# Graph network of four layers on 200,000 edges: the order of scan, placing and marking on VectorE, and the picks of layer 3

**Profiler page.** How to read it: one execution, slowest core, us unless ns; L and a number is a source line. 1 busy time by engine, 2 the same in 40 slices (tenths; PEclk the granted TensorE clock), 3 DMA queues, 4 the chain that set the end, 5 groups by cost and what they waited for, 6 DMA issues and landing times.

```text
span 7710.7 us, 88311 instructions
## 1 busy us (share of the span) xinstructions
PE 6434.2 (83%) x29581; PEld 5018.9 (65%) x29581; DVE 5475.6 (71%) x6526; ACT 2257.0 (29%) x5060; POOL 5715.9 (74%) x5990
## 2 busy tenths in 40 slices
PE   0799999999789999999579999999309999999995
PEld 0577777777567777777457777777306666666664
DVE  6587777787767777777777777777546777777773
ACT  5133333333312222222310000000005555555552
POOL 7777777777677777777767777777777777777776
PEclk9999999999879999999779999999759999999996
DMA  8366666666533333333223333333225555555552
GB/s 324 91 152 150 150 152 150 150 153 150 132 71 83 83 83 83 83 84 84 64 58 74 75 76 74 75 74 74 54 43 134 140 140 140 140 139 141 139 139 80
DMA packets 1078223, 863.66 MB, mean 112 GB/s; under 512 B 583026, under 2 KB 881908, under 8 KB 1077652
## 3 DMA queue, kind: packets, MB, share of 16 engines
q1 hardware_dynamic: 868736, 647.39, 29.5%
q0 software_dynamic: 192944, 168.16, 14.8%
q10 hardware_dynamic: 16100, 42.46, 1.4%
HBM read 491.74 MB, written 365.68 MB: 111 GB/s over the span
## 4 chain that ended last, share of the span: by engine, by line
POOL 47%; issue 16%; PE 7%; DVE 3%; DMA 1%; ACT 0%; POOLq 0%; DVEq 0%
POOL G L695 41%; PE pOdd L931 4%; POOL R_hidden L716 2%; POOL R L716 2%; POOL first_rows L656 1%; PE pRows L931 1%; DVE onehot L1343 1%; DVE S L1392 1%; DMA G<-table,idx 1%; PE pOdd L923 0%; DVE G L1355 0%; PE pEven L1033 0%; ACT G L842 0%; PE pT L1019 0%; PE pEven L1040 0%
## 5 line engine op out<-in xcount | busy, mean ns | idle before, releaser
L695 POOL DMA_INDIRECT G<-table,idx x2796 | 2645.0, 946 | 895.5 <-issue 794.5
L695 POOL DMA_INDIRECT G<-table,e_dst x2497 | 2368.4, 948 | 796.4 <-issue 755.0
L1278 DVE TENSOR_TENSOR_SCAN K<-mask_f,K,pT 48x512 f32<-48x512 bf16 x782 | 1005.5, 1286 | 889.7 <-PE pT L1019 756.2
L931 PE MATMUL pOdd<-h_high,onehot 128*128 128x480 f32 (+1 forms) x3880 | 1519.6, 392 | 0.0
L931 PE MATMUL pOdd<-h_low,onehot 128*128 128x480 f32 (+1 forms) x3880 | 1490.6, 384 | 0.0
L931 PE MATMUL pRows<-h_high,onehot 128*128 128x480 f32 (+1 forms) x2430 | 952.3, 392 | 4.1 <-DVE h_low L1131 4.1
L931 PE MATMUL pRows<-h_low,onehot 128*128 128x480 f32 (+1 forms) x2430 | 920.1, 379 | 0.0
L813 ACT ACTIVATE K<-pT 48x512 f32<-48x512 f32 x782 | 462.6, 592 | 1542.4 <-PE pT L1019 1540.9
L1343 DVE TENSOR_TENSOR onehot<-mask_f,pEven 128x2560 fp32r<-128x2560 f32 (+1 forms) x390 | 892.5, 2289 | 17.2 <-DMA mask_f<-pick_row 17.2
L1019 PE MATMUL pT<-ident,G 128*112 128x128 f32 x3128 | 482.5, 277 | 450.9 <-DMA G<-table,idx 435.5
L931 PEld LDWEIGHTS pOdd<-h_high,onehot 128*128 128x128 f32 x3880 | 751.2, 194 | 128.9 <-issue 3.9
(11 more groups left out here) (213 smaller groups left out, 11134.1 us busy)
## 6 DMA issues: line engine op xcount, KB each, us to landing
prefix<-O_hidden SPq DMA_DIRECT2D x390, 512.0 KB, 3.2
mask_f<-same_row SPq DMA_DIRECT2D x392, 256.0 KB
prefix<-O SPq DMA_DIRECT2D x194, 512.0 KB, 3.5
G<-first_rows SPq DMA_DIRECT2D x784, 96.0 KB
G<-table,idx POOLq DMA_INDIRECT x2796
G<-table,e_dst POOLq DMA_INDIRECT x2497
first_rows<-zeros ACTq DMA_DIRECT2D x14, 2688.0 KB, 15.8
K<-in_ea_dram SPq DMA_DIRECT2D x588, 64.0 KB
```

Source lines behind the costliest of these rows:

```text
L695: pool.indirect_dma_start(rows[:, slot, j, 0:widths[l]], None, table[l], bass.IndirectOffsetOnAxis(ap=at[:, n, j:j + 1], axis=0))\
L931: last = pe.matmul(out[:, 0:(stop - first) * D], rows_of[:, g, :], part[:, first:stop, :].rearrange("p b d -> p (b d)"), start=False, stop ...
L1278: dve.tensor_tensor_scan(K[r, c.slot, :], mask_of(c, r), pT[c.slot % 2][r, :], K[r, (c.slot - 1) % RING, CHUNK - 1:CHUNK], ALU.mult, ALU.add)\
```

**Timings so far.**

| quantity | value |
|---|---|
| median of 3 runs | 7697.9 us (7694.78 to 7698.1) |
| the profiled execution, its own time | 7712.45 us |
| its span in the trace | 7710.7 us |
| PE (TensorE matmul) busy | 6434.2 us, 83% |
| DVE (VectorE) busy | 5475.6 us, 71% |
| POOL (GpSimd) busy | 5715.9 us, 74% |
| ACT (ScalarE) busy | 2257.0 us, 29% |
| chain of waits, share of POOL at the gathers (L695) | 41% |

**Reference program.**

```python
def reference(x, src, dst, edge_attr_16, edge_attr_32, edge_weight1, ...):   # 12,500 nodes x 48; 200,000 edges sorted by dst
    h = relu(layernorm(x))
    x = x + segment_sum(relu(concat(h[dst], h[src], edge_attr_32) @ W1 + b1) @ W2 + b2, dst)     # layer 0, hidden width 128
    ...                                             # layer 1: softmax over a node's edges; layer 2: segment maximum
    h = relu(layernorm(x))
    e = concat(h[src], h[dst], edge_attr_16)                                                     # layer 3
    m = relu(relu(e @ W1 + b1) @ W2 + b2) @ W3 + b3
    return x + segment_sum(m, dst) / max(count(dst), 1)
```

**Patch.** In layers 0 and 3, `scan` moves on VectorE from behind `place_edge_pick` and `mark_edge_pick` to ahead of them. In layer 3 the picked chunks become those at places 0 and 2 of every five from chunk 12 on, 152 in all. A pick of layer 3 is now summed in two steps of five groups, where it was three steps of three or four, and marked 12 chunks ahead of its own, where it was 13. The picks of layer 0 stay as they are. `unchosen_more` grows so that the table of masks holds the added picks.

```diff
@@ -50,8 +50,9 @@
 PICK_COLUMN = TJ - 1
 ROW_RING = 4
 PICK_RING = 4
-EDGE_PICK_CYCLE = {0: 2, 3: 3}
-EDGE_PICK_LAG = {0: 4, 3: 5}
+EDGE_PICK_CYCLE = {0: (2, (0,)), 3: (5, (0, 2))}
+EDGE_PICK_LAG = 4
+EDGE_PICK_STEPS = 2
 SCATTER_AT = 2
 EARLY_CHUNKS = range(SCATTER_AT, RING - 2)
 ROUND = 1.5 * 2.0 ** 23
@@ -65,7 +66,9 @@
 
 def edge_picks(l, chunks):
 
-    return list(range(RING + EDGE_PICK_LAG[l], chunks, EDGE_PICK_CYCLE[l]))
+    cycle, places = EDGE_PICK_CYCLE[l]
+    first = RING + EDGE_PICK_LAG
+    return [n for n in range(first, chunks) if (n - first) % cycle in places]
 
 
 class Chunk:
@@ -217,7 +220,7 @@
         e_start, e_max, e_tmp = (e_all[:, i * EC:(i + 1) * EC] for i in range(3))
         e_halves = sb("e_halves", [P, 2 * EC], bf16)
         e_half, e_half2 = (e_halves[:, i * EC:(i + 1) * EC] for i in range(2))
-        unchosen_more = sb("unchosen_more", [P, 512], f8)
+        unchosen_more = sb("unchosen_more", [P, 768], f8)
         pick_id_i = sb("pick_id_i", [P, SPAN + PICK_GROUPS], i32)
         pick_id = sb("pick_id", [P, SPAN + PICK_GROUPS])
         row_stat = sb("row_stat", [P, 2])
@@ -563,7 +566,7 @@
 
                 def load_edge_rows(c, l=l):
 
-                    i = edge_pick_at(l, c.n + RING + EDGE_PICK_LAG[l] - 2)
+                    i = edge_pick_at(l, c.n + RING + EDGE_PICK_LAG - 2)
                     first = range(2) if c.n == 0 else []
                     for k in [*first, *([i] if i is not None and i >= 2 else [])]:
                         if EDGE_PICKS_BEFORE[l] + k >= 2:
@@ -1055,9 +1058,9 @@
                 def sum_edge_pick(c, l=l):
 
 
-                    steps = min(EDGE_PICK_CYCLE[l], EDGE_PICK_LAG[l] - 2)
+                    steps = EDGE_PICK_STEPS
                     for k in range(steps):
-                        i = edge_pick_at(l, c.n + RING + EDGE_PICK_LAG[l] - 2 - k)
+                        i = edge_pick_at(l, c.n + RING + EDGE_PICK_LAG - 2 - k)
                         if i is None:
                             continue
                         out = edge_sum[l][i % len(edge_sum[l])]
@@ -1295,7 +1298,7 @@
 
                 def mark_edge_pick(c, l=l):
 
-                    i = edge_pick_at(l, c.n + RING + EDGE_PICK_LAG[l])
+                    i = edge_pick_at(l, c.n + RING + EDGE_PICK_LAG)
                     if i is None:
                         return
                     dve.wait_ge(edge_row_in[i % 2], edge_row_count(l, i))
@@ -1439,10 +1442,10 @@
                 if l in STREAMED:
                     link(dve.memset(S_duo[:, 1, 2 * P - 1:2 * P], 0.0 if l == 1 else -BIG))
                     link(dve.tensor_copy(S_duo[:, 1, 4 * P - 1:4 * P], seed[:, l - 1:l]))
-                stages = {0: [(0, spread_dst), (0, place_edge_pick), (0, mark_edge_pick), (2, scan)],
+                stages = {0: [(0, spread_dst), (2, scan), (0, place_edge_pick), (0, mark_edge_pick)],
                           1: [(2, turn_out), (0, turn_in), (0, place_next), (1, scan_streams), (0, mark_next)],
                           2: [(2, turn_out), (0, turn_in), (0, place_next), (1, scan_streams), (0, mark_next)],
-                          3: [(0, spread_dst), (0, place_edge_pick), (0, mark_edge_pick), (3, scan)]}[l]
+                          3: [(0, spread_dst), (3, scan), (0, place_edge_pick), (0, mark_edge_pick)]}[l]
                 if l in MLP:
                     by_chunks(stages, NCH)
                 else:
```

**Outcome.** The kernel now needs 1.2% less time.

| kernel | median | ratio to before, 95% interval |
|---|---|---|
| before | 7698.0 us | |
| after | 7607.5 us (7605.7 to 7610.1) | 0.9882 [0.9867, 0.9896] |

The account below looks back on a forecast made before the run. The prediction took GpSimd's row gathers to pace both MLP layers, with TensorE held back every second chunk in layer 0. It summed 7698 - 48 (layer 0) - 20 (layer 3) = 7630 us, range 7608 to 7665.

Parts of the forecast that it names:

- The wait for the scan in layer 0: Layer 0: TensorE's layer-1 weight load waits 0.98 us every second chunk for VectorE's scan; scanning first removes it.
- The size of that gain, forecast as 48 us: Layer 0 falls back on the 1.25 us gather pace: 1358 gathers save 0.038 us each, 52 us, counted as 48.
- The gathers as the limit of layer 3: Layer 3: GpSimd's row gathers, 1160 in 1450 us at 1.25 us each, are the floor; waits for TensorE only 4.3 us.
- The discount for uneven work in layer 3, 12 of 32 us: Layer 3: 26 fewer gathers save 32 us; TensorE and GpSimd end about level, so unevenness leaves 20 us counted.
- The way to a slower kernel, 7770 us: Layer 3: TensorE already the limit, picks' 120 us paid in full against layer 0's 48; slower by over 0.2%: chance 0.05.
- the two terms: The forecast's savings: 48 us in layer 0 from scanning first, 20 us in layer 3 from 26 fewer gathers.

**Why the direction and the mechanism were right and the time was 22 us off.**

The change gained 90.5 us (7698.0 to 7607.5 us) by two independent causes. The main one is layer 0: with the scan ahead of placing and marking, TensorE no longer waits 0.98 us in every second chunk; that order alone, in layer 0 alone, took 62 us off (7700.2 to 7637.7 us). The second is 26 gathers fewer in layer 3: the new picks alone took 31 us off (7700.2 to 7669.3 us). The forecast of 7630 us had both causes and sized both too small: 48 us for layer 0, and 20 us for layer 3 after a discount of 12 us that the runs don't bear out.

- **The wait for the scan in layer 0: right.** The trace of the kernel before names ScalarE's copy as the releaser of the wait. The forecast said that the scan ends last, as it ended at 1507.88 us and the waiting weight load began at 1508.00 us. The times alone don't decide this, as the copy named ended at 1507.90 us; but by the code that copy is the next chunk's, for which this weight load doesn't wait, and the new order removed the wait (139.5 us in 600 to 1900 us before, 0.0 us after). With 379 gathers of layer 0 left out, the layer of the kernel before took 1739.5 us as against 1738.7 us, so that the gathers were not what held it; with the scan first in this layer alone it took 1679.0 us.
- **The size of that gain, forecast as 48 us: too small, measured 59 to 62 us.** The forecast priced the gathers' pace, 1358 times 0.038 us. In the traces the stretch from the first to the last gather of layer 0 fell by 45.1 us (1892.1 to 1847.0 us), near what the term said. The gathers of layer 0 before and after, with their first and last start:

```profile
L695 POOL DMA_INDIRECT G<-table,idx x1358: 942/947/990, 145.9 to 2038.0; - x194
```
```profile
L698 POOL DMA_INDIRECT G<-table,idx x1358: 940/944/987, 144.5 to 1991.5; - x194
```

The term left out the end of the layer. While TensorE was the limit, GpSimd ran ahead of it, and when the last gather started, 17.9 us were left until the last chunk's `spread_dst` (2038.0 to 2055.9 us). Once the gathers are the limit, 4.3 us are left (1991.5 to 1995.8 us). That is another 13.6 us, and 45.1 + 13.6 = 58.7 us is the whole difference of the layer.
- **The gathers as the limit of layer 3: right.** Without 379 of them the layer of the kernel before fell from 1793.2 to 1603.7 us.
- **The discount for uneven work in layer 3, 12 of 32 us: this step failed.** The forecast compared 0.31 us a chunk of new matmuls with 0.35 us a chunk of TensorE's waits for gathered rows, found the two engines level, and took 20 us. By these figures TensorE would have needed 4.598 - 0.35 + 0.31 = 4.56 us a chunk, and the gain would have been 16 us; the new picks alone gained 31 us. The matmuls were priced well (21 at 0.22 us, 4.6 us a pick, where the forecast's two rows stand 0.21 us apart; measured 4.51 us a pick, 0.30 us a chunk). The room was not: with 379 gathers fewer the layer of the kernel before fell from 4.598 to 4.112 us a chunk, so that the room was 0.49 us. The waits for rows are only a part of it. In the window of 6100 to 7200 us TensorE's whole idle time in the kernel before is 78 of 1100 us, 0.33 us a chunk, and even this is short of 0.49 us. Matmuls behind a wait also took longer: at 6515.36 us, 1.4 us after 1.96 us of idling had ended, four transposes took 1.06 us where the same four take 0.63 us at 1508.97 us. The timeline, and windows of 1 us around the fall of the clock (length, then busy us and instructions of PE, PEld, DVE, ACT and POOL, granted clock, DMA share, GB/s):

```profile
6513.92 0.65 PE L1019 MATMUL pT<-ident,G 128*112 128x128 f32 x4 [1.96 <-DMA G<-table,idx]
...
6515.36 1.06 PE L1052 MATMUL pRows<-ident,S 128*128 128x128 f32 x4
```
```profile
6514.00:6515.00 1.00, 1.00 (x6) 0.76 (x7) 0.33 (x1) 0.39 (x1) 0.89 (x1) 1.00 0.54 116
6515.00:6516.00 1.00, 1.00 (x6) 0.68 (x4) 0.97 (x2) 0.60 (x2) 0.80 (x1) 0.58 0.14 25
6516.00:6517.00 1.00, 1.00 (x3) 0.55 (x3) 1.00 (x1) 0.83 (x2) 0.70 (x2) 0.50 0.14 20
```

The granted clock fell from 1.00 (2.4 GHz) to 0.50 (1.2 GHz). Such stretches are few: in windows of 1 us from 6100 to 7200 us, the clock was below 1.00 in 30 of 1100, and what it lacked there adds up to 12.0 us, 0.05 us a chunk. With the gathers left out, and with the new picks, none of the 1100 windows was below 1.00. So the busier TensorE kept its clock, which gave back 0.05 us a chunk of the room; where the remaining 0.11 us (0.49 - 0.33 - 0.05) lies stays open, and the modelled ends of matmuls are one candidate.
- **Unevenness cost nothing at two picks in five.** After the change 0.09 us a chunk of room is left (4.503 against 4.413 us), and the gathers still set the pace, 1.248 us each. GpSimd may run up to 8 chunks ahead, which probably evens out a cycle of 5 chunks; no run has a shorter lead. The new order isn't needed for it either: with the old order in layer 3 the kernel took 7608.3 us.
- **The way to a slower kernel, 7770 us, did not come about,** but its mechanism is real at a higher count: with 190 picks in layer 3 the kernel took 7734.5 us, slower than before (ratio 1.0044), and already 163 picks gained nothing over the 152 of the change.

The errors of the two terms, some 12 us and 11 us, both on the same side, make up the 22.5 us between 7630 and 7607.5 us. The low end of the range, 7608 us, is what the full 32 us of layer 3 and 58 us of layer 0 give; the measured time lies 0.5 us below it.

The Trainium skill, Perfetto Trace Analysis, Identifying the Most-Contended Engine, takes busy time as a fair measure for GpSimd of how close it is to its limit, and says of TensorE that its matmul busy share is not one and that its weight loads' share is to be used. In layer 3 before (6030 to 7430 us), TensorE's matmuls were busy 93%, its weight loads 63% and GpSimd 76% (1297.6, 881.4 and 1058.7 of 1400 us), and leaving out gathers is what shortened the layer. So the trace agrees with the sentence on TensorE: the matmuls' 93% would have named the wrong engine. It does not agree with that on GpSimd as a measure of room, since GpSimd was the limit at 76%: some 0.30 us between two gathers counts as idle, in every one of the 1.25 us.

The Trainium skill, TensorE: Matmul & The Clock Gate, Wait — 56ns, not 53.3ns?, gives a start-to-start time at 2.4 GHz of columns / 2.4 GHz + 2.5 ns, measured there on matmuls of 128 and 512 columns back to back, by which an estimate for 480 columns is 202.5 ns. The trace of before has more, 0.21 to 0.22 us from one of a pick's matmuls to the next at a granted clock of 1.00, each fp32r and with weights of its own; which of these makes the difference no run shows.

**What to carry to other kernels.**

To learn which engine holds a stage, take work away from the suspected one and look whether the stage gets shorter: 379 gathers fewer left layer 0 of the kernel before as long as it was, though GpSimd looked nearly as full as in layer 3 (busy 73% against 76%). Price the room of an engine that waits by such a run too, since its idle rows understated it (0.35 and 0.33 us against 0.49 us a chunk in layer 3 before). When a stage's limit moves from a consumer to the producer that runs ahead of it, count also the backlog at the end of the stage, which goes away (13.6 us here). A discount for unevenness needs a reason in the queues: here one of 12 us was taken, and with a lead of up to 8 chunks none was paid.

**What the runs showed of the hardware beyond that.**

In the profiled executions of layers 0 and 3, GpSimd's gathers took either 943 to 944 ns or 946 ns on average. The profiled execution of the kernel before had 946 ns and took 7712.45 us, while its medians in three sessions were 7698.0 to 7700.2 us; that of the kernel after had 944 ns. In a fourth session, where all seven runs of the kernel before took 7711.9 to 7713.5 us, the kernel before without 379 gathers a layer had 946 ns. The profiled executions of two other kernels had 943 and 944 ns there and were faster than their other three runs (7617.9 us against 7628.4 to 7631.6 us with 163 picks in layer 3; 7443.1 us against 7451.4 to 7453.8 us for the kernel after without the gathers). 5300 gathers by 2.5 ns are an estimated 13 us, which fits these differences of 8 to 14 us. So one kernel probably shows both levels in different executions, but no kernel was profiled at both. What sets the level is open; TensorE's mean granted clock was 0.94 at either.
